# First layer's rows through the queries' tile, the inversion one beat earlier, and weight splits over three steps through the projections' weight tiles

**Profiler page.** The page is one execution under the profiler, slowest core; times in us unless marked ns, Lnnn a source line. Parts: engine busy times, 40 slices in busy tenths (PEclk is TensorE's granted clock), DMA queues, the critical chain, the costliest instruction groups (busy, mean ns, idle before and its releaser), DMA issues. The chain is left out here.

```text
span 1291.2 us, 16429 instructions
## 1 busy us (share of the span) xinstructions
PE 1068.5 (83%) x5888; PEld 553.2 (43%) x5888; DVE 897.5 (70%) x1708; ACT 563.2 (44%) x814; POOL 322.6 (25%) x281
## 2 busy tenths in 40 slices
PE   3467876999989898898857557899999999999965
PEld 3134432443535353333222224555555555555532
DVE  5586588878877785675454534688888787888862
ACT  0114344554545454454643312455555544445441
POOL 3001012223322231222333200232223322223331
PEclk9678787998999899898969778999999999999988
DMA  6443444748475564542644341111211121122000
GB/s 193 129 139 105 123 141 128 220 133 263 123 232 187 161 176 94 153 131 75 203 155 167 99 183 46 58 66 66 78 70 65 66 82 66 65 79 86 34 17 33
DMA packets 77424, 151.56 MB, mean 117 GB/s; under 512 B 28768, under 2 KB 33504, under 8 KB 76320
## 3 DMA queue, kind: packets, MB, share of 16 engines
q1 hardware_dynamic: 59376, 95.71, 23.7%
q10 hardware_dynamic: 12096, 33.58, 7.7%
q0 software_dynamic: 5872, 21.24, 5.3%
HBM read 106.45 MB, written 44.04 MB: 117 GB/s over the span
## 5 line engine op out<-in xcount | busy, mean ns | idle before, releaser
L1055 DVE TENSOR_REDUCE NMAX<-pm 128x4 f32<-128x512 f32 x256 | 164.2, 684 | 97.1 <-PE pm L394 96.6
L720 ACT ACTIVATE PT<-ps,SCALE 128x512 f32<-128x512 f32 x256 | 161.0, 680 | 115.7 <-PE ps L394 112.7
L1478 PE MATMUL t_pa<-IT,t_XT 128*128 128x512 f16 x768 | 172.5, 381 | 1.5 <-DVE t_XT L1822 1.5
L394 PE MATMUL pm<-WU,IT 128*128 128x256 f16 x512 | 89.3, 292 | 61.2 <-DVE NMAX L1055 40.7
L394 PE MATMUL pw<-INV,W1MP 128*128 128x512 f16 x256 | 94.0, 409 | 49.1 <-DVE MSG L1086 49.1
L1731 POOL TENSOR_TENSOR t_RSTD<-t_VE,t_MHALF 128x1 f32<-128x1 f32 x48 | 33.8, 703 | 328.8 <-DVE t_VE L1776 328.8
L1478 PEld LDWEIGHTS t_pa<-IT,t_XT 128*128 128x128 f16 x768 | 75.4, 98 | 86.5 <-issue 2.0
L741 ACT ACTIVATE H<-pw,HBB,HSB 128x512 f32<-128x512 f32 x64 | 49.8, 778 | 129.1 <-PE pw L394 128.8
L394 PE MATMUL pw<-XW,W1P 128*128 128x512 f16 x384 | 99.5, 397 | 1.9 <-DVE XR L1103 1.9
L1646 ACT ACTIVATE t_XBF<-t_XB,t_NMR,t_RSTD 128x1024 bf16<-128x1024 f32 x16 | 19.8, 1240 | 170.8 <-DVE t_NMR L1780 170.8
L394 PEld LDWEIGHTS pm<-WU,IT 128*128 128x128 f16 x512 | 46.8, 101 | 110.6 <-issue 49.1
(11 more groups left out here) (262 smaller groups left out, 2098.4 us busy)
## 6 DMA issues: line engine op xcount, KB each, us to landing
head_messages<-MU SPq DMA_DIRECT2D x64, 256.0 KB, 3.2
WG<-in_ctx_t ACTq DMA_DIRECT2D x8, 1024.0 KB, 4.9
WD<-in_x ACTq DMA_DIRECT2D x8, 1024.0 KB, 6.5
q_parts<-WD SPq DMA_DIRECT2D x32, 256.0 KB, 2.8
IT<-q_parts SPq DMA_DIRECT2D x64, 128.0 KB, 3.1
XR<-in_x ACTq DMA_DIRECT2D x8, 1024.0 KB, 7.6
MSG<-head_messages SPq DMA_DIRECT2D x16, 512.0 KB
x<-XR ACTq DMA_DIRECT2D x16, 512.0 KB, 6.1
```

Source lines behind the costliest of these rows:

```text
L394: return nc.tensor.matmul(dst, l, r, start=first, stop=last, **kw)
L720: nc.scalar.activation(PT[:, g % 2, 2 * j + e, :], ps[e][:], ACT.Exp, scale=SCALE[:, b % 3:b % 3 + 1]).then_inc(ps_read[e], 1)
L1055: nc.vector.tensor_reduce(NMAX[:, t:t + 2, 2 * p:2 * p + 2], pm[i][:].rearrange("p (t e k) -> p t e k", t=2, k=LAND), AX_X, ALU.max, negat ...
L1478: return nc.tensor.matmul(dst, l, r, start=first, stop=last, **kw)
```

**Old kernel.**

| what | value |
|---|---|
| median of three runs | 1297.92 us (1296.48 to 1298.88) |
| the profiled execution's own time, and its span | 1292.97 us, 1291.2 us |
| mean granted clock of TensorE | 0.915 |
| busy: TensorE, VectorE, ScalarE, GpSimd | 83%, 70%, 44%, 25% |
| TensorE busy, 300 to 360 us | 59.51 of 60 us, granted clock 1.00 |
| TensorE busy, 648 to 660 us and 708 to 720 us | 0.22 and 0 of 12 us |
| granted clock, 648 to 660 us, 714 to 720 us and 720 to 726 us | 0.50, 0.50 and 0.50 |
| one lot's high part on ScalarE | 1.14 us (median of the 8 lots of IT) |

**Reference program.**

```python
q = conv1(layernorm(x), to_q_w, to_q_b)            # (b, 256, 1024)
k = v = conv1(source, to_k_w, to_k_b) @ proj_k     # (b, 256, 128)
prob = softmax(q.k / 4)                            # 16 heads of 16
msg = merge_w @ (prob.v) + merge_b
h = relu(batchnorm(mlp_w1 @ concat(layernorm(x), msg) + mlp_b1))
x = x + tanh(g_xattn[0]) * (mlp_w2 @ h + mlp_b2)
# later, tile by tile: x @ identity.T, a second attention,
# and a quantised feed-forward with w_gate, w_up, w_down
```

**Change tried.** The projections' weights WQP and WK share one tile, QKW. The first layer's rows are normalised into QHL (batches 0 to 5), into half of IT (batch 6) or PT (batch 7), two rows at once, and no longer into INV; the broadcast into INV no longer waits for them. VectorE inverts the sums in beat 3, ahead of which all work of beat 3 for the layers is done, and not at the end of beat 4. The splits are spread over steps 6, 7 and 8 (8, 4 and 8 lots), through two staging buffers in PROJ and QKW in place of four in IT and four in PT; lot i+2 is fetched when the low part of lot i is done, also across steps.

```diff
-        STAGES = [IT[:, 0]....bitcast(F32)[:, i * N:(i + 1) * N] for i in range(4)]
-        LAST_STAGES = [PT[:, i // 2]....[:, (i % 2) * N:(i % 2 + 1) * N] for i in range(4)]
+        STAGES = [PROJ[:].rearrange("p t k -> p (t k)"), QKW[:]]
+        two_rows = lambda t: t.bitcast(F32).rearrange("p (c n) -> p c n", c=CH)
+        PASSED = [two_rows(QHL.rearrange("p t c n -> p (t c n)"))] * (BATCH - 2)
+        PASSED += [two_rows(IT[:, 0, 0:2 * CH, :]...), PT[:, 0].rearrange("p (c h) n -> p c (h n)", c=CH)]
...
-        EARLY = (*WG_LOTS, *WD_LOTS, *WU_LOTS)
-        SPLITS = ((BATCH - 1, 2, EARLY), (BATCH, 7, (*IT_LOTS,)))
+        SPLITS = ((BATCH - 2, 4, (*WG_LOTS, *WD_LOTS)), (BATCH - 1, 4, (*WU_LOTS,)), (BATCH, 7, (*IT_LOTS,)))
...
   SyncE, inverses(b)
                     sp.wait_ge(inv_out, 16 * (b + 1))
-                    sp.wait_ge(xw_low, CH * (b + 1))
                     sp.dma_start(INV[:], inv_dram...to_broadcast(...)).then_inc(inv_in, 16)
...
   ScalarE, query_high(b, u), ahead of the write of QHL; VectorE's query_low alike, for CH * (b - 2)
+                    if u == 0 and b >= 3:
+                        act.wait_ge(xw_low, CH * (b - 3) + 1)
...
   VectorE, norm_again(b, c)
-                    else:
-                        dve.wait_ge(xw_low, CH * b + c)
-                    nc.vector.tensor_scalar(INV[:], XR[:, b % 2, c, :], ...)
+                        if b == BATCH - 2: ...   # scores of batch 6 done
+                        elif b == BATCH - 1: ... # messages of batch 7 but the last group done
+                        else:
+                            dve.wait_ge(q_out, 32 * CH * (b + 3))
+                    nc.vector.tensor_scalar(PASSED[b][:, c, :], XR[:, b % 2, c, :], ...)
...
   VectorE, beat(s, k)
                 elif k == 3:
-                    low_again(s - 1, 0)
-                    norm_again(s - 1, 1)
+                    layers(s, k)              # low_again(s - 1, 0), norm_again(s - 1, 1)
+                    invert(s - 1)
                 elif k == 4:
-                    residual(s - 2, 1)
                     key_parts(s + 2)
+                    layers(s, k)              # residual(s - 2, 1), low_again(s - 1, 1)
                     query_low(s + 2, 0)
-                    low_again(s - 1, 1)
-                    invert(s - 1)
...
-                if s == SCALE_STEP and k == 9:
+                if s == SCALE_STEP and k == 15:
                     weight_scales()
...
   GpSimd, fetch_again(i)
-                    if 4 <= i < len(EARLY) or i >= len(EARLY) + 4:
-                        pool.wait_ge(w_low, i - 3)
-                    pool.dma_start(lot_view(staged(i), n), lots[n][1]).then_inc(again_in[i % 4], 16)
+                    elif i >= 2:
+                        pool.wait_ge(w_low, i - 1)
+                    pool.dma_start(lot_view(STAGES[i % 2], n), lots[n][1]).then_inc(again_in[i % 2], 16)
   GpSimd, beat(s, k)
-                if s == BATCH - 1 and k == 1:
-                    for i in range(4):
-                        fetch_again(i)
-                elif s == BATCH and k == 2:
-                    for i in range(4):
-                        fetch_again(len(EARLY) + i)
+                before = split_at(s, k - 1) if k else split_at(s - 1, BEATS - 1)
+                if before is not None:
+                    fetch_again(split_order.index(before) + 2)
+                if s == SPLITS[0][0] and k == 1:
+                    for i in range(2):
+                        fetch_again(i)
```

More of the change, by code:

```diff
@@ L73, in attention_phase @@
         max_dram = nc.dram_tensor("weight_maxima", (WEIGHTS, P), F32, kind="Internal").ap()
-        WQP = sb("WQP", [P, 2, CH, D], F16); WK = sb("WK", [P, CH, D]); BQ = sb("BQ", [P, CH]); BK = sb("BK", [P, CH])
+        QKW = sb("QKW", [P, N]); BQ = sb("BQ", [P, CH]); BK = sb("BK", [P, CH])
         PROJ = sb("PROJ", [P, NT, LAND])
@@ L116, in attention_phase @@
         POW2 = sb("POW2", [P, WEIGHTS]); UP = sb("UP", [P, WEIGHTS])
+        WQP = QKW[:, 0:N // 2].bitcast(F16).rearrange("p (t c d) -> p t c d", t=2, c=CH)
+        WK = QKW[:, N // 2:N].rearrange("p (c d) -> p c d", c=CH)
         QS = IT
@@ L126, in attention_phase @@
         MEASURED = [MORE[:, i, :] for i in range(2)]
-        STAGES = [IT[:, 0].rearrange("p t n -> p (t n)").bitcast(F32)[:, i * N:(i + 1) * N] for i in range(4)]
-        LAST_STAGES = [PT[:, i // 2].rearrange("p h n -> p (h n)")[:, (i % 2) * N:(i % 2 + 1) * N] for i in range(4)]
+        STAGES = [PROJ[:].rearrange("p t k -> p (t k)"), QKW[:]]
         halves = lambda t: t.rearrange("p c n -> p (c n)").bitcast(F16).rearrange("p (c n t) -> p c n t", n=N, t=2)[:, :, :, 1]
@@ L135, in attention_phase @@
         ALLMAX = MORE[:, 0, 0:WEIGHTS * P].rearrange("p (w q) -> p w q", q=P)
+        two_rows = lambda t: t.bitcast(F32).rearrange("p (c n) -> p c n", c=CH)
+        PASSED = [two_rows(QHL.rearrange("p t c n -> p (t c n)"))] * (BATCH - 2)
+        PASSED += [two_rows(IT[:, 0, 0:2 * CH, :].rearrange("p t n -> p (t n)")), PT[:, 0].rearrange("p (c h) n -> p c (h n)", c=CH)]
         QF = XIN[:, 0, :].rearrange("p (a n) -> p a n", a=2)
@@ L177, in attention_phase @@
         xr_ready = sem("xr_ready"); x1_out = sem("x1_out")
-        lot_in = [sem(f"lot_in{i}") for i in range(2)]; again_in = [sem(f"again_in{i}") for i in range(4)]
+        lot_in = [sem(f"lot_in{i}") for i in range(2)]; again_in = [sem(f"again_in{i}") for i in range(2)]
         lot_max = sem("lot_max"); max_out = sem("max_out"); max_in = sem("max_in")
@@ L247, in attention_phase @@
         IT_LOTS, WG_LOTS, WU_LOTS, WD_LOTS = range(0, 8), range(8, 12), range(12, 16), range(16, 20)
-        EARLY = (*WG_LOTS, *WD_LOTS, *WU_LOTS)
-        SPLITS = ((BATCH - 1, 2, EARLY), (BATCH, 7, (*IT_LOTS,)))
-        staged = lambda i: STAGES[i % 4] if i < len(EARLY) else LAST_STAGES[i % 4]
+        SPLITS = ((BATCH - 2, 4, (*WG_LOTS, *WD_LOTS)), (BATCH - 1, 4, (*WU_LOTS,)), (BATCH, 7, (*IT_LOTS,)))
         split_order = [n for _, _, of_step in SPLITS for n in of_step]
@@ L366, in _ @@
             sp.dma_start(BQB, bq.unsqueeze(0).to_broadcast([P, D])).then_inc(wq_in, 16)
-            sp.dma_start(WK[:], rows(wk_t)).then_inc(wk_in, 16)
+            sp.dma_start(WK, rows(wk_t)).then_inc(wk_in, 16)
             for dst, src in WEIGHTS_IN:
@@ L590, in layer2, with layers @@
                     last.then_inc(pw_full[i], 1)
+            def layers(s, k):
+                if k < 8:
+                    layer2(s - 2, k // 2, k % 2)
+                if k == 7:
+                    layer1(s - 1, 0, 0)
+                elif k >= 8:
+                    layer1(s - 1, k - 8, 1)
+                    if k < 15:
+                        layer1(s - 1, k - 7, 0)
             def beat(s, k):
@@ L609, in beat @@
                     query(s + 2, k - 3)
-                if k < 8:
-                    layer2(s - 2, k // 2, k % 2)
+                layers(s, k)
                 if k == 4:
                     query(s + 2, 1)
[L614 to L619, removed]
                 if k in TURNS:
@@ L754, in high_part, with layers @@
                 elif n == IT_LOTS[0]:
-                    act.wait_ge(w_low, len(EARLY))
-                act.wait_ge(again_in[i % 4], 16 * (i // 4 + 1))
-                nc.scalar.activation(lots[n][2][0], lot_view(staged(i), n), ACT.Identity, scale=UP[:, w:w + 1]).then_inc(w_high, 1)
+                    for j in range(2):
+                        act.wait_ge(ps_full[j], BEATS * BATCH)
+                    act.wait_ge(xw_low, CH * (BATCH - 1))
+                if i == 0:
+                    act.wait_ge(w_scale, 5)
+                act.wait_ge(again_in[i % 2], 16 * (i // 2 + 1))
+                nc.scalar.activation(lots[n][2][0], lot_view(STAGES[i % 2], n), ACT.Identity, scale=UP[:, w:w + 1]).then_inc(w_high, 1)
+            def layers(s, k):
+                if k in (6, 10):
+                    store(s - 2, k // 8)
+                if k >= 8:
+                    relu(s - 1, k - 8)
+                if k == 11:
+                    load_xr(s)
             def beat(s, k):
@@ L769, in beat @@
                     query_high(s + 2, k - 3)
[L770 to L773, removed]
+                layers(s, k)
                 if k == 8:
                     load_x(s + 3)
-                elif k == 11:
-                    load_xr(s)
                 if k in TURNS:
@@ L990, in norm_again @@
                         dve.wait_ge(scales, SCALES * (b + 1))
-                    else:
-                        dve.wait_ge(xw_low, CH * b + c)
-                    nc.vector.tensor_scalar(INV[:], XR[:, b % 2, c, :], MV[:, b, c, 0:1], RSX[:, b, c:c + 1], ALU.subtract, ALU.mult).then_inc(xw_done, 1)
+                        if b == BATCH - 2:
+                            for e in range(2):
+                                dve.wait_ge(ps_full[e], BEATS * (BATCH - 1))
+                        elif b == BATCH - 1:
+                            dve.wait_ge(pv_full, 8 * BATCH - 1)
```

(64 more changed lines are left out.)

**Estimate beforehand.** TensorE was taken to bound the middle of the attention phase, but to stand still in two waits near its end. Terms -30 - 3 - 6 + 8 + 3 + 4 = -24 us gave 1274 us, between 1258 and 1291.

**After the run.** The kernel now needs 2.4% less time.

The changed kernel takes 1266.55 us (median of four runs, 1263.61 to 1268.21) beside 1297.20 us for the kernel before, a ratio of 0.976 with a 95% interval of 0.9739 to 0.9782: 31 us or 2.4% faster.

A forecast was written before the change was run, and what follows sets the result against it.

The forecast's parts named there:

- The two stalls of steps 7 and 8 follow the burst of fetches and shrink to 2.4 us, -30 us: Steps 7 and 8: TensorE's two message waits, 34.7 us, shrink to 2.4 us each once the fetches move, saving 30 us.
- "undisturbed" waits: TensorE's five message waits between 240 and 640 us, 11.8 us in all, 2.4 us each, taken as the target.
- The earlier inversion saves half of the 11.8 us of short waits, 6 us: Five message waits between 240 and 640 us: inverting a beat earlier saves half of their 11.8 us, 6 us.
- The granted clock gives back 3 us behind the two stalls: Steps 7 and 8: the clock, granted at 0.5 behind each gap, gives back perhaps 3 us.
- Shallow staging costs 8 us in step 8 and 3 in step 7, the splits in step 6 another 4: Two stages make a lot take 4.1 us, not 2.7: 8 us in step 8, about 3 in 7; longer step 6, 4.
- The way to the other side: Step 6 fetches stall ScalarE and delay the broadcast; shallow staging costs 20 us more: about 1314 us; chance of slower 0.07.

**Why the prediction was right in its number and wrong in its reasons.**

The forecast was 1274 us, between 1258 and 1291; measured were 1266.55 us. The total holds, but it is the sum of two large errors of opposite sign, and that they cancel is luck. From step 6 to the end the forecast was -18 us (30 for the stalls and 3 for the clock against 15 of costs), and the traces show +0.5. For steps 1 to 5 it was -6 us, and they show -28.8; the start took 1.0 more.

**The main cause of the gain.** VectorE inverts the message sums in beat 3 instead of beat 4, and INV is free, so the broadcast follows at once; in steps 1 to 4 it has landed before VectorE comes to scale the messages. With the inversion put back at the end of beat 4, and everything else changed, the kernel took 1302.95 us, 0.4% more than before. With the inversion early but the broadcast waiting for the first layer's rows again it took 1281.09 us, which keeps a little over half of the gain. With the weight splits put back as they were it took 1260.79 us, which keeps all of it.

**"The two stalls of steps 7 and 8 follow the burst of fetches and shrink to 2.4 us, -30 us": wrong.** TensorE's two waits went from 34.7 to 23.6 us, 11 us and not 30. The splits alone, in the kernel before, shortened the two waits to 22.1 us and gave 1.0005 of its time, since step 6 and what follows step 8's stall took most of it back. With the splits put back as they were, and the rest changed, the two waits were 20.5 us. The step that failed was to take what was in flight beside the long store for its cause. The store of the inverse sums also took 8.8 us in step 8 of the changed kernel, with no fetch in flight; what is there in each of these steps is 1 MB of message loads. From the end of the issue of these loads to the issue of the broadcast it takes 10.3 to 11.3 us in steps 5 to 8 of the changed kernel, whether the store goes out 7.5, 5.8, 2.6 or 1.7 us after it. The burst added to that: 17.3 us in step 7 before, 9.7 with the splits alone changed. In steps 1 to 4 of the kernel before the inversion was so late (15.5 us behind the loads and more) that its store met nothing and took 1.5 us. The "undisturbed" waits, from which the 2.4 us came, were thus mostly those of stores that went out behind the loads. Nor were they all undisturbed. In step 5 of the kernel before, with neither message loads nor fetches in flight, the store took 7.9 us behind a 2 KB store from another queue. TensorE stood 8.6 us there for a bank of maxima, a row that the forecast didn't read.

**"The earlier inversion saves half of the 11.8 us of short waits, 6 us": wrong by a factor of almost five.** Steps 1 to 5 gave 28.8 us. The price was read from one row, TensorE's wait for the messages, 2.4 us a time. Two more costs hang on the same stall. VectorE, which serves its list in order, stood for the broadcast with maxima ready to be read (4.5 us in step 4), so TensorE waited for that bank too (1.5 us in step 4). In steps 1 to 5 together these waits for the maxima went from 17.7 to 2.9 us, those for the messages from 12.6 to 6.0. And behind the gap TensorE ran at a granted clock of 0.50, in step 4 for about 3 us. In steps 1 to 4 together, 13.5 us of idle time and 9.9 us of slower matmuls went, out of 23.4.

The Trainium skill, page "TensorE: Matmul & The Clock Gate", section "HAM oscillation — how this bites in real kernels", describes this pattern: a wait in every round of a loop slows the work behind it too. This trace agrees, 0.61 us for a matmul behind the gap against 0.39 without it.

**"The granted clock gives back 3 us behind the two stalls": not seen.** From step 6 to the end the matmuls took 6.1 us more than before, not less; the mean granted clock rose from 0.85 to 0.91 in step 7 but fell from 0.95 to 0.90 in step 6.

**"Shallow staging costs 8 us in step 8 and 3 in step 7, the splits in step 6 another 4": about right where it can be read.** A lot of IT took 3.7 us instead of 2.7, forecast 4.1; over 7 intervals that is 6.6 us. It stands against 3.3 us won at the stall of step 8 (19.0 to 15.7), and from step 8 to the end the kernel lost 4.7 us. Step 6 lost 2.6. Step 7 won 6.8, where its stall became 7.8 us shorter (15.7 to 7.9), which leaves 1.0 for the staging there.

**The way to the other side,** fetches in step 6 that stall ScalarE ahead of its exponentials, was real but small: ScalarE waited 8.8 us for one lot there and TensorE 5.4 us for the exponentials, and step 6 grew by 2.6 us, not 17.

**What stays open.** Moving the last batch's store and broadcast to ScalarE's queue left the store at 6.2 us and the kernel at 0.9789 of the time before. So the queue is not what holds the store. That the message loads do is argued and not shown: no run took them away or changed how they are spread over the engines. The Trainium skill, page "DMA: Bandwidth & Descriptors", section "Queues, rings and completion order", says that a completion is written only after every earlier write of that engine, across its queues. By that rule the store's completion waits for the earlier writes of its engines, whichever queue issued them. The 6.2 us agree, and so do the 7.9 us behind the 2 KB store in step 5 of the kernel before; neither proves it. The kernel with late inversion and all other changes is 0.4% slower than before; its steps 1 to 5 take 6.0 us more and TensorE waits oftener for the maxima there, but which part of the change does that is open. So is whether the four-stage splits are really better than the two-stage ones, and what the earlier inversion gives in the kernel before with nothing else changed.

**What to carry to other kernels.**

A short wait that recurs in every round of a pipeline can be worth more than two long ones at its end: price it by the whole round, with what stands behind the waiting engine in its list and the clock after the gap, not by the one row that names it. When a small transfer looks slow, list all that is in flight beside it and look for a place where the suspect is absent; here the kernel before had one, step 5, where the store took 7.9 us without any fetch. And where several changes come together, move each alone before giving any of them the credit: the splits, most of the diff, were worth nothing clear of noise, and one line moved by a beat carried it all, together with the tile that let its transfer go.

**What the runs showed of the hardware.**

A 64 KB store took 1.5 us when nothing else moved and 8.8 us when issued 1.7 us after 1 MB of loads from the same queue. From another queue, 3.4 us after such loads, it took 6.2 us. Issued 3.7 us after a 2 KB store of GpSimd's queue, with no load or fetch in flight, it took 7.9 us. While the 512 KB broadcast is alone in flight, in step 8 of the changed kernel, the DMA engines' mean busy share is near a half, at 115 to 131 GB/s (columns as above):

```profile
676.00:678.00 2.00, 0.00 (x0) 0.00 (x0) 0.00 (x0) 0.00 (x0) 0.00 (x0) 0.50 0.43 131
678.00:680.00 2.00, 0.00 (x0) 0.00 (x0) 0.00 (x0) 0.00 (x0) 0.00 (x0) 0.50 0.49 115
```

The Trainium skill, page "DMA: Bandwidth & Descriptors", section "Rules for kernel authors", says that a leading broadcast of c copies confines a transfer to at most c engines. This broadcast leads with 8 copies, and a share of at most 0.49 agrees with 8 engines of 16; no run here changed its order.
